# One filler product a step in the first attention of stages 1 to 3, with new orders of weaving

### What is the reference?

```python
def _local_window_mask(seq_len, window, global_tokens, causal, dtype):
    i = jnp.arange(seq_len)[:, None]
    j = jnp.arange(seq_len)[None, :]
    blocked = jnp.abs(i - j) > window
    if causal:
        blocked = blocked | (j > i)
    is_global = (i < global_tokens) | (j < global_tokens)
    return jnp.where(blocked & ~is_global, -inf, 0.0)
# layer 0: q, k, v projections, rope, softmax(q k^T + mask) v, output projection;
# then a light/heavy feed-forward block with 48 steps of coordinate descent,
# three more attentions and three more feed-forward blocks
```

### Which lines change?

`scores` issues one filler in stages 1 to 3 where it issued none; stage 0 keeps its three. Both strings are replaced; they have the same lengths and the same counts of "f" and "s" as before.

```diff
-WEAVE = ("sfsfffsffsffsfffsffsfsfsfffsfsffsfffsfsffsfsfsffsfsffsfsfsfsfsssfssfssffsfffffssfssfsfsfsfsfsffsffsf"
...
+WEAVE = ("fffffffsfsffsffsffssffffsfsffssffsfsfsffsfsfssfsffsfsffsffsfsfsfssssfssfsfsfffffssfsfsfsfsfsfsfsfsffsf"
...
-END = ("ffffsffsfffsffsssfffffffsfsffsfffsfffsfffffffffffffffffffffsfffffffsfsffssfffssffffsffffsfffffsfffff"
...
+END = ("ffffffsffsfffsfsfffssffffffssfsffsffsfsfsffsfsfsffsffffffffsfsfffffffsfffffffsffsffsfffsssffffsfssfs"
+       "sffffffffffffffffffffssfffffffsfsffffffffffffffsfsfsfffsffffffffsffsfsfsfsffffsfsfsfffsffffffffssfss"
...
             def scores(b, u, alone):
 
                 qt, hp = UNITS[u]
-                idle = 3 if alone else 0
+                idle = 3 if alone else 1
                 at = 2 * (u % 2) if alone else 0
```

More of the change, by code:

```diff
@@ L141 @@
 SECOND += [f"m{m}" for m in range(6)] + ["y70", "y71"]
-WEAVE = ("sfsfffsffsffsfffsffsfsfsfffsfsffsfffsfsffsfsfsffsfsffsfsfsfsfsssfssfssffsfffffssfssfsfsfsfsfsffsffsf"
-         "sfsffffsffsfffssffsssfffffsfsfsffsfssffsfsfsffsfffssffffsfsfssffsfsffffffsfffsffsfffsfsfsfffsfffffsf"
-         "fsfsfffsffsffssfssffsfsffsffsfssfffsffs")
-END = ("ffffsffsfffsffsssfffffffsfsffsfffsfffsfffffffffffffffffffffsfffffffsfsffssfffssffffsffffsfffffsfffff"
-       "ffsfffsffsffffffffffssfffffffffffffsffssfsffsffffsffffffffsssfsfsffffffsfsffffffffffffsfsffsfsffsffs"
-       "ffsfsfssssfffsfsfssfsffssfsfsfffffsfssfsfsssfsfffsfsffsffsffsffsffsfsfsfffsfsffffsfffsssffffffsffsfs"
-       "fffffffsffssfsfsffffffsffffffsff")
+WEAVE = ("fffffffsfsffsffsffssffffsfsffssffsfsfsffsfssfsffsfsffsffsfsfsfssssfssfsfsfffffssfsfsfsfsfsfsfsfsffsf"
+         "sfsfffffsfffsfssffsssffsfffffssffffsffsfsfsfsfffsfsffffffffsfffffsffsffsfsfsffsfsfsfsfsfsfssfsffffsf"
+         "fsffsffsfsfssfsfsffsfssfsfffssffsfffffs")
+END = ("ffffffsffsfffsfsfffssffffffssfsffsffsfsfsffsfsfsffsffffffffsfsfffffffsfffffffsffsffsfffsssffffsfssfs"
+       "sffffffffffffffffffffssfffffffsfsffffffffffffffsfsfsfffsffffffffsffsfsfsfsffffsfsfsfffsffffffffssfss"
+       "ffssffsfffsffsffffffsfsfsffssffsfffsffsffffsssssffffsffsffsffsffsffssffffsfsfffffsfffssffffsffsffffs"
+       "ffsfsfffsffssffsfffffsfsffffffff")
 assert WEAVE.count("f") == len(FIRST) and WEAVE.count("s") == len(SECOND)
```

### Where does the old version spend its time?

The page is one execution under the profiler, slowest core; times in us unless marked ns, Lnnn a source line. Parts: engine busy times, 40 slices in busy tenths (PEclk is TensorE's granted clock), DMA queues, the critical chain, the costliest instruction groups (busy, mean ns, idle before and its releaser), DMA issues.

```text
span 1739.3 us, 25240 instructions
## 1 busy us (share of the span) xinstructions
PE 1567.2 (90%) x8336; PEld 1045.5 (60%) x8336; DVE 1102.3 (63%) x4708; ACT 516.1 (30%) x1130; POOL 217.8 (13%) x339
## 2 busy tenths in 40 slices
PE   7998998889999799889999889889998988998869
PEld 3565554558866556456866656445666675785535
DVE  4665767765557865775556885655777666436552
ACT  2325113323443212223343220322342231232220
POOL 2001002020120211002120110100102002203010
PEclk9999999679999899798999989855898999999989
DMA  8000111035520102005531102100006252562100
GB/s 362 2 35 23 48 52 49 1 118 173 177 80 31 49 28 91 25 22 186 194 110 55 49 28 81 47 1 1 25 19 224 73 163 74 203 213 88 37 19 24
DMA packets 42465, 142.54 MB, mean 82 GB/s; under 512 B 4833, under 2 KB 20193, under 8 KB 39905
## 3 DMA queue, kind: packets, MB, share of 16 engines
q1 hardware_dynamic: 39264, 132.53, 22.5%
q0 software_dynamic: 3072, 8.39, 1.4%
HBM read 123.74 MB, written 17.17 MB: 81 GB/s over the span
## 4 chain that ended last, share of the span: by engine, by line
PE 69%; DVE 17%; ACT 5%; issue 3%; DMA 3%; POOL 2%; SPq 0%; DVEq 0%; ACTq 0%; POOLq 0%
PE ps L562 40%; PE ps L650 4%; PE ps L716 3%; PE ps L665 2%; PE ps L739 2%; PE ps L863 2%; PE ps L699 2%; ACT one L1569 2%; PE ps L577 2%; PE ps L568 2%; DVE small L1784 2%; PE ps L935 1%; DVE ps L1952 1%; PE ps L646 1%; DVE two L1893 1%
## 5 line engine op out<-in xcount | busy, mean ns | idle before, releaser
L562 PE MATMUL ps<-xnT,ring 128*128 128x512 f32 x544 | 257.5, 623 | 5.0 <-DVE xnT L1778 2.6
L562 PEld LDWEIGHTS ps<-xnT,ring 128*128 128x128 f32 x544 | 106.0, 200 | 128.1 <-issue 121.7
L1569 ACT ACTIVATE one<-ps,small 128x288 f32<-128x288 f32 (+2 forms) x256 | 104.7, 458 | 242.0 <-DVE small L1952 242.0
L1952 DVE CUSTOM_DVE_ANT_0 ps<-ps,constb 128x288 f32<-128x288 f32 (+2 forms) x256 | 99.6, 431 | 58.1 <-PE ps L650 44.9
L562 PE MATMUL ps<-ring,two 128*128 128x256 f32 x516 | 130.9, 398 | 2.3 <-DVE two L2350 1.3
L562 PE MATMUL ps<-two,ring 128*128 128x128 f32 (+1 forms) x768 | 117.1, 307 | 9.1 <-DVE two L2284 5.3
L1977 DVE COPY one<-ps 128x512 f32<-128x512 f32 (+1 forms) x144 | 85.8, 596 | 49.9 <-PE ps L665 45.2
L863 PEld LDWEIGHTS ps<-small,onesk 128*128 128x128 f32 x384 | 65.4, 194 | 84.3 <-DVE small L2033 59.7
L1367 POOL TENSOR_SCALAR small<-small 128x4 f32<-128x4 f32 x44 | 13.1, 298 | 815.6 <-DVE small L1787 815.6
L562 PEld LDWEIGHTS ps<-two,ring 128*128 128x128 f32 x768 | 97.4, 199 | 24.0 <-issue 23.7
L650 PE MATMUL ps<-one 32*128 32x288 f32 (+1 forms) x384 | 80.5, 501 | 34.6 <-ACT one L1569 24.9
(11 more groups left out here) (356 smaller groups left out, 2950.4 us busy)
## 6 DMA issues: line engine op xcount, KB each, us to landing
ring<-in_experts SPq DMA_DIRECT2D x60, 768.0 KB, 4.5
ring<-in_first SPq DMA_DIRECT2D x16, 1024.0 KB, 4.8
ring<-in_first SPq DMA_DIRECT2D x12, 768.0 KB, 4.5
ring<-in_wint SPq DMA_DIRECT2D x12, 768.0 KB, 4.2
ring<-in_second SPq DMA_DIRECT2D x8, 768.0 KB, 4.6
two<-slots_in SPq DMA_DIRECT2D x9, 640.0 KB, 6.0
slots_out<-two SPq DMA_DIRECT2D x45, 128.0 KB, 4.3
ring<-in_second SPq DMA_DIRECT2D x8, 512.0 KB, 4.2
```

The lines of the kernel that those rows point to most:

```text
L562: ins = T.matmul(out_, lhs(k), rhs(k), start=start and k == ks[0], stop=stop and k == ks[-1])
L1569: taken(A(probs[:, slot_of(u), j, 0:WIN[qt]], psb((b, "S", u, j))[:, 0:WIN[qt]], ACT.Exp, bias=nm[:, u % 2, j:j + 1], scale=-1.0), (b, "S" ...
L1952: V.tensor_tensor_reduce(out=o, in0=o, in1=KB("mask0")[:, WOFF[qt]:WOFF[qt] + WIN[qt]], scale=-1.0, scalar=BIG, op0=ALU.add, op1=ALU.min, ...
```

### How long did it take before?

| what | value |
|---|---|
| time, median of 3 (lowest to highest) | 1731.65 us (1730.31 to 1739.76) |
| profiled execution, its own time | 1741.05 us |
| span of the profile | 1739.3 us |
| mean granted clock of TensorE | 0.911 |
| TensorE matmul busy | 1567.2 us (90%) |
| VectorE busy | 1102.3 us (63%) |
| ScalarE busy | 516.1 us (30%) |
| chain that ended last: TensorE, VectorE, ScalarE | 69%, 17%, 5% |

### What was predicted before the run?

The prediction took TensorE to bound the kernel, at a reduced clock in the first attention of the woven stages. It summed 1731.65 - 29 (clock returned) + 12 (fillers on the path) to about 1715 us, range 1676 to 1748 us.

### What happened to the run time?

New time over old: 0.9932, so faster.

The changed kernel takes 1728.03 us (median of 20 runs, 1713.8 to 1745.63); the kernel before, measured again beside it, takes 1740.49 us (median of 20, 1730.31 to 1747.46). The ratio is 0.9932, with a 95% interval of 0.9913 to 0.9952: 0.7% faster. Two of the changed kernel's 20 runs, 1742.16 and 1745.63 us, were in a slower state and are left out of the ratio, but not out of the median.

A forecast was written before the change was run, and what follows sets the result against it.

The forecast's parts named there:

- The order was counted as zero: In the woven stages: the order of the chunks also moves, counted as zero us.
- The filler was to bring back the clock: Attention of stages 1 to 3: one filler a step returns clock, 60 to 70% of about 44 us, so 29 us.
- Most fillers were to fall into gaps: Stages 1 to 3: many of 108 fillers, 0.25 us each, fall into gaps before scores; about 12 us on the path.
- The prediction's way to end slower: One filler doesn't lift the clock, each costs 0.5 us; half of 108 on the path make 27 us, 1759 us; 0.19 for slower.
- The bare step was to come from 3.5 to about 2.3 us: Stage 3's bare attention, 1145 to 1220 us: 22 steps going from 3.5 towards 2.3 us, some 26 us.
- Faster products were to be time: First attention of stages 1 to 3: full clock may give 26 us in stage 3, perhaps 18 us in stages 1 and 2.
- "faster" was the side given most: Whole kernel: 0.61 for faster by over 0.5%, 0.20 for within 0.5%, 0.19 for slower by over 0.5%.

### Why was the prediction right in direction and wrong in its reasons?

The main cause of the measured outcome is the new order of stage 3. With that string alone, no filler and the old order in the other stages, the kernel took 0.9896 of the time before (0.9858 to 0.9934); with both new strings and no filler 0.9887; with the filler as well 0.9932. The string moves 154 products, seven expert tiles of the previous sequence's second half, out of the tail of stage 3 (from the second layer's banded attention to the end) and into the part ahead of it, the first attention and the feed-forward with its 48-step chain. There they cost nothing: that part took 231.9 us instead of 235.4 us. The tail, which must do what is left, shrank from 390.6 to 368.5 us (384.3 to 390.6 us in three traces with the old tail, 367.6 to 374.6 us in five with the new one); the moved products are 26.2 us of its busy time, and its idle time didn't fall. Moving nine chunks forward within the attention, with the tail's work unchanged, gave a ratio of 0.9998.

The steps of the prediction that failed are the first two here; the others follow from the second.

- *The order was counted as zero, without a reason.* The prediction didn't count what is left of the older sequence when stage 3's attention and chain are over. The two strings alone show it: before, the fifth chunk of expert tiles (t4) has just been passed when the banded attention begins, after, the twelfth (t11). This term, held at zero, was the gain: the new orders alone took 18 us off on one chip (1732.61 to 1714.18 us), the new string of stage 3 alone 21 us on another (1734.46 to 1713.12 us).
- *The filler was to bring back the clock, counted as 29 us.* Those were 60 to 70% of 44 us, and 26 of the 44 us lay in stage 3's bare stretch, the part of its attention with few or no chunks of the older sequence between the units. With the filler and the old orders, the clock of that attention went from 0.54 to 0.60, and stretches of 58 and 31 us were still spent at the 1.2 GHz level, the second one running past its end. The kernel took 1.0134 of the time before: 23 us slower, not 17 us faster. With the new orders the clock there was 0.72 without the filler and 0.78 with it.
- *Most fillers were to fall into gaps, 12 us on the path.* The filler stands behind the wait for both score banks, so it starts when the previous exponential ends and delays the scores: 5.49 us a pair of steps with it and 4.82 us without, both at full clock, 0.34 us each. Over 108 fillers that would be 36 us if every step were bare; the two measured nets are 23 us with the old orders and, as the difference of the ratios 0.9932 and 0.9887, about 0.45% or 8 us with the new ones. Put ahead of the second wait, the filler left the pair of steps at 4.82 us. The prediction's way to end slower (a filler that costs and doesn't lift the clock) was thus what the filler did, with 23 us where 27 us were named.
- *The bare step was to come from 3.5 to about 2.3 us at full clock.* It measured 2.41 us without and 2.74 us with the filler. Stage 0's 2.02 us was a poor yardstick: there the scores alternate between two pairs of banks, and its rows show no wait for an exponential ahead of a step's fillers and scores.
- *Faster products were to be time, 44 us in all.* Breaking up the bare stretch by moving nine chunks forward raised the clock of attention and chain from 0.74 to 0.81 and took 11.9 us off TensorE's busy time, for 2.3 us of that stretch and nothing in the total. While the loop runs through VectorE and ScalarE, faster products mostly ended in longer waits here.

The time, 1728.03 us, lies inside the range of 1676 to 1748 us, and "faster" was the side given most. That was luck: of the gain of 17 us that was forecast, 12.5 us came, from a term that the forecast held at zero, less a term that it held to be the gain.

What stays open: why the moved products cost nothing in stage 3's first part. There the clock rose with them, from 0.74 to 0.86, and the busy time hardly changed (209.5 and 204.9 us), so against the kernel before they seem to be paid by quicker products. Against the kernel with only the nine chunks moved forward, they add 7.3 us of busy time (197.6 to 204.9 us) and take 8.5 us off the idle time (35.6 to 27.0 us), so there they lie in gaps as well. No run separated the two.

### What carries over to other kernels?

When two streams of work are woven and one goes on alone at the end, count the products that each order leaves for that end before looking at clocks: here real work put into a stretch that waits on other engines cost nothing there, and it was off the tail. A filler belongs ahead of the wait that it is to bridge, not behind it, where it was one more link of the loop (0.34 us a step); even ahead of it, it brought nothing here. And don't price a low granted clock by its shortfall where the chain of waits also runs through other engines: move it and time it.

### What did the runs show of the hardware?

Bare steps of the same loop ran at full clock with no filler at all: with the new orders and no filler, TensorE was granted 1.00 from 1190 to 1260 us, with 0.96 us idle once a pair of steps. In the kernel before, the same loop was at 0.50 for 96 us without a break, with TensorE shown busy 86 to 96% of the time, against 86 to 88% in the bare part at full clock. The loop thus ran at either level, and with the old orders one filler in each step left it at the lower one for stretches of 58 and 31 us.

The Trainium skill's page "TensorE: Matmul & The Clock Gate", section "Terms", puts the cost of the throttle at the throttled time multiplied by the share of pulses that is lost. The runs here don't bear that out as wall time. On the chip that they share, the kernel before has a shortfall (one minus the mean granted clock, times the span) of 148 us in the mean of its 17 runs, and the order with nine chunks pulled forward within stage 3 one of 135 us in the mean of 12; by that rule the time would be an estimated 13 us shorter. The ratio of the two is 0.9998 (0.9974 to 1.0022), which leaves room for 5 us at most.
